# The row stride of the feature buffer goes from 516 to 528 words

**Trace summary.** One profiled execution on the slowest core, in us unless ns is written; L12 is line 12 of the kernel. 1 busy time (PEld: TensorE's weight loads), 2 busy tenths in 40 slices (PEclk: granted clock), 3 DMA queues, 4 the chain that ended last, 5 costly groups with the idle time before them and its releaser, 6 DMA issues.

```text
span 567.3 us, 9228 instructions
## 1 busy us (share of the span) xinstructions
PE 548.4 (97%) x3404; PEld 495.4 (87%) x3404; DVE 349.7 (62%) x1328; ACT 344.2 (61%) x399; POOL 101.0 (18%) x105
## 2 busy tenths in 40 slices
PE   8999999999999999999999999999999999999980
PEld 7888888888888888888889999999999999999970
DVE  2898898857685949799779750246105620456436
ACT  3654556554556555577777765586548754685722
POOL 4740000000000000123397520031003100202102
PEclk9999999999999999999999999999999999999995
DMA  7979799969896868700025588768777877867740
GB/s 304 388 279 394 302 385 389 419 214 415 317 379 232 344 250 311 282 2 0 2 75 181 192 300 294 273 221 328 283 268 260 296 273 268 282 268 276 280 175 38
DMA packets 22846, 148.06 MB, mean 261 GB/s; under 512 B 2449, under 2 KB 3217, under 8 KB 6417
## 3 DMA queue, kind: packets, MB, share of 16 engines
q1 hardware_dynamic: 22384, 147.07, 68.9%
q10 hardware_dynamic: 416, 0.39, 0.2%
HBM read 143.26 MB, written 4.19 MB: 260 GB/s over the span
## 4 chain that ended last, share of the span: by engine, by line
PE 86%; DVE 9%; POOL 3%; issue 1%; ACT 0%; DVEq 0%; ACTq 0%; POOLq 0%
PE banks L423 36%; PE banks L447 22%; PE banks L449 21%; PE banks L407 5%; POOL feats L226 2%; DVE nodes L568 2%; DVE stats L561 2%; DVE nodes L589 2%; POOL mx_norm L212 1%; PE banks L473 1%; PE banks L491 1%; DVE moments L564 1%; DVE nodes L551 0%; DVE feats L669 0%; DVE nodes L831 0%
## 5 line engine op out<-in xcount | busy, mean ns | idle before, releaser
L423 PE MATMUL banks<-feats,ring 128*128 128x512 f32 x1024 | 245.9, 398 | 0.0
L447 PE MATMUL banks<-feats,ring 128*128 128x260 f32 x1024 | 245.2, 284 | 0.5 <-DVE nodes L551 0.5
L449 PE MATMUL banks<-feats,ring 128*128 128x256 f32 x1024 | 244.5, 281 | 0.0
L423 PEld LDWEIGHTS banks<-feats,ring 128*128 128x128 f32 x1024 | 191.5, 188 | 42.9
L447 PEld LDWEIGHTS banks<-feats,ring 128*128 128x128 f32 x1024 | 192.9, 188 | 0.7 <-DVE nodes L551 0.7
L449 PEld LDWEIGHTS banks<-feats,ring 128*128 128x128 f32 x1024 | 193.0, 189 | 0.1
L283 ACT ACTIVATE ring<-marks 128x2048 fp32r<-128x2048 uint8 x64 | 122.5, 1914 | 87.3 <-PE banks L423 87.3
L541 DVE TENSOR_SCALAR_CACHE_REDUCE marks<-raw 128x512 uint8<-128x512 f32 x256 | 159.3, 681 | 16.3 <-DMA raw<-in_adj_cols_dram 15.3
L283 ACT ACTIVATE ring<-raw 128x2048 fp32r<-128x2048 f32 x64 | 122.0, 1913 | 71.1 <-PE banks L449 71.1
L738 DVE SCALAR_TENSOR_TENSOR x1T_sb<-wide 128x256 f32<-128x256 f32 x32 | 13.5, 422 | 103.8 <-ACT wide L328 103.5
L212 POOL TENSOR_TENSOR roots<-spread,exponents 128x8 f32<-128x8 f32 x8 | 13.1, 1643 | 230.3 <-DVEq L520 230.3
(11 more groups left out here) (112 smaller groups left out, 324.2 us busy)
## 6 DMA issues: line engine op xcount, KB each, us to landing
raw<-in_adj_cols_dram SPq DMA_DIRECT2D x128, 1024.0 KB, 5.2
wide<-in_x_dram SPq DMA_DIRECT2D x4, 1024.0 KB, 7.9
wide<-in_x_cols_dram SPq DMA_DIRECT2D x7, 512.0 KB, 13.0
out_dram<-nodes SPq DMA_DIRECT2D x7, 512.0 KB, 8.0
wide<-in_x_cols_dram SPq DMA_DIRECT2D x2, 256.0 KB, 3.4
out_dram<-nodes SPq DMA_DIRECT2D x1, 384.0 KB, 2.3
w_sb<-in_w_dram ACTq DMA_DIRECT2D x1, 256.0 KB, 3.6
w_sb<-in_w_dram SPq DMA_DIRECT2D x1, 256.0 KB, 7.0
```

The lines of the kernel that those rows point to most:

```text
L423: last = pe.matmul(acc[:, i, :], ring[:, n % RING, c, i * P:(i + 1) * P], feats[:, C * q + c, 0:2 * F], start=(q == 0 and c == 0), stop=(q ...
L447: pe.matmul(acc[:, i, 0:G], columns, feats[:, t, F:FW], start=(t == 0), stop=False)
L449: last = pe.matmul(acc[:, i, 0:F], columns, feats[:, t, 0:F], start=False, stop=(t == T - 1))
```

**Timings so far.**

| what | before |
|---|---|
| median of three runs | 569.32 us |
| the profiled execution's own time | 569.2 us |
| its span | 567.3 us |
| TensorE matmuls, busy | 548.4 us (97%) |
| VectorE, ScalarE, GpSimd, busy | 349.7, 344.2, 101.0 us |
| chain that ended last | PE 86%, DVE 9%, POOL 3% |
| L423, 128 x 512 matmuls, layer 0 | x1024, 398 ns each |
| L447, 128 x 260 matmuls, layer 1 | x1024, 284 ns each |
| L449, 128 x 256 matmuls, layer 1 | x1024, 281 ns each |
| L669 on VectorE, writes a row of `feats` | 480 ns (median) |
| L831 on VectorE, writes a row of `nodes` | 482 ns (median) |
| granted TensorE clock | 1.00 until 520 us, 0.85 in the last 47 us |

**Task.**

```python
# layer 0
A = (adj != 0)
hidden = x @ W + b
x = layernorm(x + A @ hidden / sum(A, axis=0)[:, None])
# layer 1
mx  = x @ W1
XW  = tanh(|mx| / |x| * artanh(|x|)) * mx / |mx|
gamma = max(2 / (1 - sum(XW * XW)), 1e-15)
nom, den, alpha = adj @ (gamma * XW), adj @ (gamma - 1), sum(adj, axis=-1)
# from nom/den and alpha: a midpoint, scaled, mapped back and rectified
x = layernorm(x + expmap0(relu(logmap0(midpoint))))
```

**Modification.** A row of `feats` becomes 528 words long. The words 516 to 527 are never written or read. All accesses keep their place within a row and their sizes. A row of tile t began at byte 2064 t, which is 0, 16, 32 or 48 bytes past a multiple of 64 by t modulo 4; it now begins at byte 2112 t, always on a multiple. The buffer grows by 1536 bytes per partition.

```diff
-FW = 2 * F + 4
+FW = 2 * F + 16
...
-            pool.memset(feats[:, :, 2 * F + 3:FW].bitcast(F32), 0.0).then_inc(const_ready, 1)
+            pool.memset(feats[:, :, 2 * F + 3:2 * F + 4].bitcast(F32), 0.0).then_inc(const_ready, 1)
...
-                        pe.matmul(acc[:, i, 0:G], columns, feats[:, t, F:FW],
+                        pe.matmul(acc[:, i, 0:G], columns, feats[:, t, F:F + G],
                                   start=(t == 0), stop=False)
```

**Estimate beforehand.** The prediction took TensorE to bound the kernel in both products. It put the gain from row starts at zero, with perhaps 0.3 us from rounding: 569.32 - 0.3 = 569.0 us, range 566.3 to 570.2 us.

**After the run.** About level: a run takes 0.34% less time than it did.

| | before | with the change |
|---|---|---|
| median time | 569.24 us (6 runs, 568.84 to 569.92) | 567.18 us (6 runs, 566.86 to 567.73) |
| ratio | | 0.9966, 95% interval 0.9955 to 0.9976 |
| the profiled execution's own time | 569.2 us | 567.43 us |
| its span | 567.3 us | 565.6 us |
| layer 1, start to start of a pair | 238.54 ns | 236.67 ns |

The kernel became faster by 0.34%, some 2 us. The last two lines are the distance from one start to the next, which is what a matmul costs here. They are worked out from the start times of the matmuls in the traces, which are in nanoseconds: in layer 1 as the mean over 832 pairs, from the beginning of the tenth chunk to that of the 62nd, in layer 0 over 672 matmuls, from the 11th chunk to the 53rd.

The account below looks back on a forecast made before the run.

Parts of the forecast that it names:

- faster by over 0.2%: Whole kernel: the case that the change makes it faster by more than 0.2%, chance 0.27.
- the rivals: Both layers: 3 ns back per row, 6 us faster; or 1 ns more per row, 2 us slower, 571.4 us.
- the sum: Whole kernel: zero gain from row starts, perhaps 0.3 us from rounding, 569.32 - 0.3 = 569.0 us.
- TensorE bounds both products: Both layers: matmuls set the time, 0.232 us a row in layer 0 and 0.2367 us a pair in layer 1.
- The other engines show no price of the starts: Writers of rows: VectorE's write into a row of feats takes 480 ns, the same operation into nodes 482 ns.
- the loss does not know the offset: TensorE's rows: four pairs start 0.24, 0.23, 0.24 and 0.24 us apart, none shorter beyond 10 ns rounding, so zero gain.
- The loss of some 22 ns a pair against a column a cycle: Layer 1: a pair takes 0.2367 us against 0.215 us at 2.4 GHz, one column a cycle.
- The strongest way to a gain: Both layers: reads running ahead smooth a cost over four rows; 3 ns back on 2048 rows, 6 us; faster's chance 0.27.
- The strongest way to a slower time: Buffers behind feats, moved 1536 bytes, meet TensorE's reads worse: 1 ns a row, 2 us, 571.4 us; slower's chance 0.12.

**Why the prediction was right in part and missed the likeliest case.**

The measured 567.18 us lie in the stated range, 566.3 to 570.2 us, but 1.8 us under the forecast of 569.0 us, and faster by over 0.2% had been given a chance of 0.27 only. The range held because the rivals had made it wide, not because the sum was right.

The main cause: where the rows of features begin in memory sets the pace of TensorE's matmuls in layer 1. A pair there took 238.54 ns from start to start before and 236.67 ns after, 1.87 ns less; over 1024 pairs that is 1.9 us, and the kernel gained 2.1 us by its medians (569.24 to 567.18 us). It was shown by moving the rows alone: with rows as far apart and every buffer where the change puts it, but all rows begun 16 bytes later, a pair took 238.75 ns and the kernel 569.65 us, as before the change.

- *TensorE bounds both products.* Right. It waits less than 1 us for other engines in layer 1 in both traces, and a shorter pitch came out at the end of the span almost whole.
- *The other engines show no price of the starts.* Right: VectorE's write into a row of features took 480 ns before and 482 ns after. (The 482 ns given for the write into `nodes` before is the median of its last four; over all 32 it is 479 ns.)
- *If crooked rows (begun off a multiple of 64 bytes) cost time, the rows that already begin on 64 bytes would come sooner; four starts in a row show none that does; so the loss does not know the offset, and the sum is zero.* This is the step that failed, twice. The view rounds to 10 ns, and a gain of 1.87 ns a pair is not seen in four pairs. And the test supposed that each row pays for its own start. It does not: rows of 528 words all begun 0, 32 or 48 bytes past a multiple of 64 took 236.67 ns, while rows of 520 words, which mix 0 and 32, took 238.96 ns. Rows that mix starts cost more than the mean of their starts.
- *The loss of some 22 ns a pair against a column a cycle.* The size was misread. It came from 40 us divided by 169 pairs, 236.7 ns, but that count takes in the pairs cut by the window's edges; the start times give 238.54 ns, a loss of 23.5 ns. The reading error of 1.9 ns is as large as the whole effect, and by chance 236.7 ns is the pace that the change brought. Of the loss most stayed: 236.67 ns is 21.7 ns over the 215 ns of 516 columns. Seven layouts, which differ in starts, distances and the place of the ring, came to 236.67 ns and none went lower, so it looks like a bound that these layouts do not move, though none of the runs shows what sets it. The change took away only what lay above it.
- *The strongest way to a gain, 3 ns from every row of both layers, 6 us.* The direction was right and the size was not: 1.87 ns in layer 1, nothing in layer 0 (231.68 and 231.67 ns). That layer 0 stayed is not because it doesn't depend on the layout: rows of 544 words brought it to 230.00 ns, and the ring 32 bytes further on to 232.78 ns. 516 and 528 words come out alike by chance: before, the chunks of layer 0 took from 230.88 to 232.86 ns a matmul by where their rows lay, and with the change all took 231.67 ns.
- *The strongest way to a slower time, the moved buffers.* Not seen: with the buffers moved and the rows off by 16 bytes the time was that of before (569.65 us).

The gain does not hang on the multiple of 64 bytes that the change aims at. The new distance of the rows reached the same 236.67 ns in layer 1 from three of four starts, and only 16 bytes off lost it. Why this distance of the rows does it is open. A price per row by its own start misses the rows of 520 words. The place of the rows against the ring of weights misses the kernel whose ring was moved by 48 bytes: by that idea a pair should have taken 238.75 ns, as with rows 16 bytes off, and it took 236.67 ns. What is shown is that the start modulo 64 is too coarse: before the change all chunks had the same four starts modulo 64 and took 237.87 to 238.91 ns a pair by turns. The Trainium skill, in "SBUF — State Buffer", section "Specifications (TRN2)", tells of lines of 16 bytes in this memory, where each step to a new line has a price. All starts here differ by multiples of 16 bytes, so by that alone they would be alike; the runs show a difference of 2.08 ns a pair between two of them (236.67 and 238.75 ns), so more than that line counts.

**What to carry to other kernels.**

Where a profile shows TensorE without idle time, but its matmuls start further apart than their columns take, the layout of the moving operand is worth a try, since padding costs only memory; measure several distances, because "aligned" was no guide here (520 words gained nothing, 528 gained 2 us, 544 took 565.73 us the one time it ran, 3.5 us under the median of the kernel before and 3.0 us under the one run of it timed beside, about half of that from layer 0). Read such differences from counts in long windows or from start times over hundreds of matmuls, since a view rounded to 10 ns can't show a gain of 2 ns a pair. And do not work out what one offset costs from a kernel that mixes several: rows of 520 words took 238.96 ns a pair, though rows of 528 words begun at either of their two offsets alone, 0 or 32 bytes past a multiple of 64, took 236.67 ns. Time kernels in which all rows have one offset, and then the mixture itself.

**What was not expected of the hardware.**

The pace of the matmuls depends on the layout in small fixed steps that come again to 0.01 ns: layer 1 took 236.67, 237.50, 238.75 ns a pair and layer 0 230.00, 231.67, 232.22, 232.50 or 232.78 ns a matmul where the rows lie a multiple of 64 bytes apart.

Moving the ring, from which weights are loaded and into which ScalarE writes (the buffers behind it moved too, by 256 bytes in both runs), changed layer 0's pace by 1.11 ns (32 bytes) and 0.83 ns (48 bytes), the first exactly as much as moving the rows by 32 bytes did. The Trainium skill says in "SBUF — State Buffer", section "A bandwidth-pool intuition that's wrong (but worth ruling out)", that the weights are read through a second, independent port. If that is taken to mean that the place of the weights can't matter to the reads of rows, these two runs don't agree, though they can't tell the reading of weights from ScalarE's writing.

The Trainium skill's "TensorE: Matmul & The Clock Gate", section "Wait — 56ns, not 53.3ns?", gives the distance of back-to-back matmuls of 512 columns as 215.7 ns. Layer 0 here, in float32r and with new weights for each matmul, took 230.00 ns at best at the same full clock, so that rule did not hold for it.
